# Attention outputs reach the projection through DRAM, with denominators inverted in bulk, and not through transposes

### What does this kernel compute?

```
# x: (8, 1024, 256) f32; 16 heads of 16, 4 heads of K and V, causal
xn = x * rsqrt(mean(x*x, -1) + eps) * norm_w
q, k, v = xn @ w_q, xn @ w_k, xn @ w_v          # split into heads
q, k = q * rf, k * rf                           # rf: rope factor by position and column
p = softmax(where(causal, q k^T / 4, -inf))
s = (p @ v).transpose(0, 2, 1, 3).reshape(b, n, 256)
x = layernorm(x + (x + s @ w_o))
x_scale = max(abs(x).max() / 127, 1e-5)         # one scale over all batches
acc = clip(round(x / x_scale)) @ weight_int8.T
x = layernorm(x + acc * x_scale * weight_scale.T + bias)
```

### What does the change do?

`ps_o` is still copied to `o_sb`, now into one of two buffers, and then stored to DRAM (`store_output`). For each half of the model columns and each 512 query columns, the eight heads' denominators are fetched as 128 rows of 32 (`fetch_denoms`), inverted on VectorE (`invert`) and stored (`store_inverse`); `fetch_outputs` brings the eight heads' outputs into `sT` with the head columns on the partitions, and each row of inverses 16 times into `denom_inv`; GpSimd multiplies the two (`join`). The jobs `out` and `sT` are gone. The last fetch of the last batch brings the denominators themselves, and VectorE inverts and multiplies them. `load_q` now loads one unit at a time, and some steps of other jobs move. Left out below are declarations, reused buffers (`w8_bf` lies in `prob`, one `z` buffer in `sT`) and the removal of what has no use any more.

```diff
-OUT_STEPS = 2, 6
-ST_STEPS = 3, 5, 9, 11
-WO_STEPS = 4, 7, 10, 12
+WO_STEPS = 4, 6, 12, 14
...
-SUMSQ_STEP = 3
-RMS_STEP = 7
-SCALE_STEPS = [8, 9, 14, 16]
+SUMSQ_STEP = 1
+RMS_STEP = 5
+SCALE_STEPS = [9, 11, 14, 16]
+INVERT_STEPS = [22, 31, 45, 5]
+JOIN_STEPS = [28, 40, 1, 10]
 PART_STEPS = [22, 23, 24, 25, 27, 30]
...
-LAST_STEPS = 43, 44, 45, 46
-LAST_JOBS = ("sT", 0), ("wo", 0), ("sT", 1), ("wo", 1)
...
-LN_STEP = 13
+LN_STEP = 15
...
-        o_sb = sb("o_sb", [P, CHUNK])
-        denom_inv = sb("denom_inv", [P, 4, NKV])
-        s_sb = sb("s_sb", [P, TILES, DM])
-        sT = sb("sT", [P, HALVES, 2 * P])
+        o_sb = sb("o_sb", [P, 2, CHUNK])
+        denoms = sb("denoms", [P, 8 * CHUNK // P])
+        denom_inv = sb("denom_inv", [P, CHUNK])
...
+        inverses = nc.dram_tensor("inverses", [8, CHUNK], F32).ap()
+        outputs = nc.dram_tensor("outputs", [2, UNITS, P, SEQ], F32).ap()
...
-            def load_q(half, b):
-                for j, heads in enumerate((slice(0, NKV), slice(NKV, 8))):
-                    load_stack(qst[half], 1 + half, heads, Q_ORDER, b, q_in[2 * half + j])
+            def load_q(u, b):
+                half, j = divmod(u, 2)
+                load_stack(qst[half], 1 + half, slice(NKV * j, NKV * (j + 1)), Q_ORDER, b, q_in[u])
+
+            def store_output(i, b):
+
+                u, c = divmod(i, 2)
+                sp.wait_ge(o_read, b * 8 + i + 1)
+                sp.dma_start(outputs[b % 2, u, :, c * CHUNK:(c + 1) * CHUNK], o_sb[:, i % 2]).then_inc(o_stored[i % 2], 16)
+
+            def heads_of(k, b):
+
+                h, c = divmod(k, 2)
+                return outputs[b % 2, 2 * h:2 * h + 2, :, c * CHUNK:(c + 1) * CHUNK].rearrange("u (j d) n -> (u j) d n", d=VW)
+
+            def fetch_denoms(k, b):
+
+                h, c = divmod(k, 2)
+                sp.wait_ge(o_stored[c], b * 64 + 32 * h + 32)
+                if b or k:
+                    sp.wait_ge(inverse_out, 16 * (b * 4 + k))
+                sp.dma_start(denoms[:, :], heads_of(k, b)[:, DH].rearrange("a (g w) -> a g w", g=16)).then_inc(denoms_in, 16)
+
+            def store_inverse(k, b):
+
+                sp.wait_ge(inverted, b * 4 + k + 1)
+                if b or k:
+                    sp.wait_ge(s_in, 32 * (b * 4 + k))
+                sp.dma_start(inverses.rearrange("a (g w) -> (a g) w", g=16), denoms[:, :]).then_inc(inverse_out, 16)
+
+            def fetch_outputs(k, b, inverse):
+
+                h, c = divmod(k, 2)
+                cols = slice(c * CHUNK, (c + 1) * CHUNK)
+                sp.wait_ge(o_stored[c], b * 64 + 32 * h + 32)
+                if b:
+                    sp.wait_ge(full["wo"], b * 4 - 2 + 2 * c)
+                if b or k:
+                    sp.wait_ge(joined, b * 4 + k)
+                sp.dma_start(sT[:, h, cols], heads_of(k, b)[:, 0:DH]).then_inc(s_in, 16)
+                source = heads_of(k, b)[:, DH:DH + 1]
+                if inverse:
+                    sp.wait_ge(inverse_out, 16 * (b * 4 + k) + 16)
+                    source = inverses.unsqueeze(1)
+                sp.dma_start(denom_inv[:, :], source.broadcast_to([8, DH, CHUNK])).then_inc(s_in, 16)
...
                     wait_apart(sp, pv_done, b * STEPS)
-                load_q(1, b)
+                load_q(2, b)
+                if not first:
+                    store_output(7, b - 1)
+                load_q(3, b)
+                if not first:
+                    fetch_denoms(3, b - 1)
+                if first:
+                    load_x(range(2, NB // 2), x_in)
+                store_output(0, b)
+                if not first:
+                    store_inverse(3, b - 1)
+                    fetch_outputs(3, b - 1, True)
                 load_max(1, b)
                 if first:
-                    load_x(range(2, NB // 2), x_in)
+                    load_x(range(NB // 2, NB), x_in)
+                store_output(1, b)
+                store_output(2, b)
+                fetch_denoms(0, b)
                 load_max(2, b)
-                if first:
-                    load_x(range(NB // 2, NB), x_in)
+                store_inverse(0, b)
                 if not last:
                     store_parts(0, b + 1)
+                store_output(3, b)
+                fetch_outputs(0, b, True)
+                if not last:
                     load_k(b + 1, 1 - par)
                     store_parts(1, b + 1)
-
+                fetch_denoms(1, b)
+                if not last:
                     wait_apart(sp, pv_done, b * STEPS + 2 * UNIT_STEPS)
                     load_q(0, b + 1)
+                store_output(4, b)
+                store_inverse(1, b)
                 load_max(3, b)
+                fetch_outputs(1, b, True)
                 if not last:
                     store_parts(2, b + 1)
+                    load_q(1, b + 1)
+                store_output(5, b)
+                store_output(6, b)
+                fetch_denoms(2, b)
+                if not last:
                     load_max(0, b + 1)
+                store_inverse(2, b)
+                fetch_outputs(2, b, True)
 
             every_batch(sp, batch)
+            store_output(7, NB - 1)
+            fetch_outputs(3, NB - 1, False)
...
-                elif kind == "out":
-
-                    pe.wait_ge(o_read, b * 8 + i + 1)
-                    for t in range(4):
-                        last = pe.transpose(bank_[:, t * P:(t + 1) * P], o_sb[:, t * P:(t + 1) * P], ident[:, :])
-                elif kind == "sT":
-
-
-                    wait_read(pe, "out", 6 if isinstance(b, int) and b == NB - 1 and i < 2 else 7, b)
-                    for h in range(HALVES):
-                        for t in range(2):
-                            last = pe.transpose(bank_[:, (2 * h + t) * P:(2 * h + t + 1) * P],
-                                                s_sb[:, 2 * i + t, h * P:(h + 1) * P], ident[:, :])
                 elif kind == "wo":
-                    wait_read(pe, "sT", i, b)
+
+                    pe.wait_ge(joined, b * 4 + 3 + i // 2 + (b == NB - 1 and i == 3))
                     for t in range(2):
+                        at = (2 * i + t) * P
                         for h in range(HALVES):
-                            last = pe.matmul(bank_[:, t * DM:(t + 1) * DM], (xnT[:, h, i * 2 * P:] if tail else sT[:, h])[:, t * P:(t + 1) * P],
+                            last = pe.matmul(bank_[:, t * DM:(t + 1) * DM], sT[:, h, at:at + P],
                                              w_o_sb[:, h], start=h == 0, stop=h == HALVES - 1)
...
-            job("out", 7, b, 1, ("wo", 1, b))
             pe.wait_ge(bank_read, NB * UNITS * NMB)
-            for i in (2, 3):
-                job("sT", i, b, 1, None, banks_a[i])
-            for i in (2, 3):
-                job("wo", i, b, 1, None, banks_b[i - 2], True)
+            for i in range(4):
+                job("wo", i, b, 1, None, banks_b[i])
 
...
-                elif kind == "sT":
-                    if not tail and not (isinstance(b, int) and b == 0 and i == 0):
-                        act.wait_ge(full["wo"], b * 4 + i)
-                    act.activation(xnT[:, :, i * 2 * P:(i + 1) * 2 * P] if tail else sT[:, :, :], bank_.rearrange("p (h n) -> p h n", h=HALVES),
-                                   ACT.Copy).then_inc(free["sT"], 1)
...
-                if not (isinstance(b, int) and b == 0 and i == 0):
-                    act.wait_ge(full["out"], b * 8 + i)
-                act.activation(o_sb[:, :], ps_o[:, :], ACT.Copy).then_inc(o_read, 1)
+                n = b * 4 + i // 2
+                if n:
+                    act.wait_ge(o_stored[c], 16 * n)
+                act.activation(o_sb[:, i % 2], ps_o[:, :], ACT.Copy).then_inc(o_read, 1)
...
-                elif kind == "out":
-
-                    u, c = divmod(i, 2)
-                    o = bank_.rearrange("p (t j w) -> p t j w", t=4, w=VW)
-                    dve.reciprocal(denom_inv[:, :, :], o[:, :, :, DH]).then_inc(denom, 1)
-                    dve.wait_ge(denom, b * 8 + i + 1)
-                    dst = s_sb[:, 4 * c:4 * c + 4, 4 * DH * u:4 * DH * (u + 1)].rearrange("p t (j d) -> p t j d", d=DH)
-                    dve.tensor_tensor(dst, o[:, :, :, 0:DH], denom_inv[:, :, :].unsqueeze(3).broadcast_to([P, 4, NKV, DH]),
-                                      ALU.mult).then_inc(free["out"], 1)
...
+            def invert(k, b):
+
+                dve.wait_ge(denoms_in, b * 64 + 16 * k + 16)
+                dve.reciprocal(denoms[:, :], denoms[:, :]).then_inc(inverted, 1)
...
-            job("out", 7, b, 1)
+            job("wo", 0, b, 1, banks_b[0])
+            job("wo", 1, b, 1, banks_b[1])
+            dve.wait_ge(s_in, NB * 128)
+            for half in range(2):
+                n = NB * 4 + half
+                at = slice(half * 2 * P, (half + 1) * 2 * P)
+                dve.reciprocal(denom_inv[:, at], denom_inv[:, at]).then_inc(inverted, 1)
+                dve.wait_ge(inverted, n)
```

(77 more changed lines are left out.)

### Where does the old version spend its time?

How to read it: one execution, slowest core, us unless ns; L and a number is a source line. 1 busy time by engine, 2 the same in 40 slices (tenths; PEclk the granted TensorE clock), 3 DMA queues, 4 the chain that set the end, 5 groups by cost and what they waited for, 6 DMA issues and landing times.

```text
span 1246.9 us, 23552 instructions
## 1 busy us (share of the span) xinstructions
PE 1146.2 (92%) x7461; PEld 498.5 (40%) x7461; DVE 1012.1 (81%) x3194; ACT 914.6 (73%) x2134; POOL 421.1 (34%) x631
## 2 busy tenths in 40 slices
PE   5499989999999999999999999999999999988664
PEld 2123433444344434543354434543454335334442
DVE  5588778888888888888888887888888888953898
ACT  4147767788777877687778777787768776876797
POOL 2013432235223521443223522352244321223586
PEclk9569999999999999999999999999999999999665
DMA  3732460305130343006120603033300611000123
GB/s 109 160 52 69 149 128 9 45 2 104 39 53 2 65 78 53 2 14 129 27 28 2 115 28 51 2 68 75 53 2 16 127 30 25 2 2 1 34 102 135
DMA packets 45818, 68.23 MB, mean 55 GB/s; under 512 B 10240, under 2 KB 27392, under 8 KB 45696
## 3 DMA queue, kind: packets, MB, share of 16 engines
q1 hardware_dynamic: 45696, 66.74, 26.1%
HBM read 41.81 MB, written 24.12 MB: 53 GB/s over the span
## 4 chain that ended last, share of the span: by engine, by line
PE 73%; POOL 6%; issue 6%; DVE 5%; DMA 4%; ACT 3%; SPq 2%; POOLq 0%; ACTq 0%; DVEq 0%
PE ps_o L585 21%; PE ps_t L567 19%; PE ps_m L553 18%; PE ps_j L536 4%; PE ps_j L508 3%; POOL qkv L1206 3%; PE ps_j L523 2%; ACT prob L754 2%; PE ps_j L503 2%; DMA scratch<-parts 2%; DMA qst<-max_rows 1%; DVE masked L937 1%; PE ps_j L530 1%; PE ps_j L497 1%; POOL z_rstd L1156 1%
## 5 line engine op out<-in xcount | busy, mean ns | idle before, releaser
L754 ACT ACTIVATE prob<-ps_t 128x512 f32<-128x512 f32 (+3 forms) x1536 | 686.9, 496 | 246.1 <-PE ps_t L567 242.0
L937 DVE CUSTOM_DVE_ANT_0 masked<-ps_m,causal 128x128 bf16<-128x128 f32 (+3 forms) x1024 | 446.9, 486 | 77.2 <-PE ps_m L553 70.3
L567 PE MATMUL ps_t<-qst,kst 99*128 99x512 bf16 (+3 forms) x1536 | 480.0, 330 | 8.4 <-DMA qst<-max_rows 6.5
L553 PE MATMUL ps_m<-kst,qst 96*128 96x512 bf16 (+3 forms) x1536 | 453.4, 336 | 23.8 <-DMA qst<-scratch 18.4
L941 DVE TENSOR_REDUCE maxes<-ps_m 128x1 f32<-128x512 f32 x512 | 331.6, 685 | 54.5 <-PE ps_m L553 49.6
L1171 POOL TENSOR_SCALAR_AFFINE_SELECT prob<-prob 128x512 f32<-128x512 f32 x256 | 163.1, 637 | 583.6 <-ACT prob L754 583.6
L585 PE MATMUL ps_o<-prob,vst 128*32 128x512 f32 (+3 forms) x3072 | 328.6, 500 | 4.0 <-ACT o_sb L763 2.7
L553 PEld LDWEIGHTS ps_m<-kst,qst 96*128 96x128 bf16 x1536 | 140.4, 98 | 285.2 <-DVE maxes L937 92.8
L567 PEld LDWEIGHTS ps_t<-qst,kst 99*128 99x128 bf16 x1536 | 147.8, 98 | 185.4 <-ACT prob L754 109.2
L585 PEld LDWEIGHTS ps_o<-prob,vst 128*32 128x32 f32 x3072 | 61.5, 108 | 130.9 <-issue 84.8
L937 DVE DVE_READ_ACCUMULATOR2_ANT maxes<- 128x1 f32 x1024 | 84.9, 83 | 0.0
(11 more groups left out here) (133 smaller groups left out, 891.4 us busy)
## 6 DMA issues: line engine op xcount, KB each, us to landing
qst<-scratch SPq DMA_DIRECT2D x192, 128.0 KB, 5.6
scratch<-parts SPq DMA_DIRECT2D x15, 768.0 KB, 5.8
rows<-in_L_attn_x_dram SPq DMA_DIRECT2D x8, 1024.0 KB, 8.5
kst<-scratch SPq DMA_DIRECT2D x48, 128.0 KB, 4.3
out_dram<-prob SPq DMA_DIRECT2D x8, 512.0 KB, 2.9
scratch<-parts SPq DMA_DIRECT2D x10, 384.0 KB, 4.0
out_dram<-s_sb SPq DMA_DIRECT2D x4, 512.0 KB, 2.9
out_dram<-resid SPq DMA_DIRECT2D x4, 512.0 KB, 2.9
```

The source lines that it names most:

```text
L553: last = pe.matmul(ps_m[:, g, n * length:(n + 1) * length], qst[u // 2][0:KROWS, NKV * (u % 2) + j, qt * P:(qt + 1) * P], kst[par][0:KROWS ...
L567: pe.matmul(ps_t[:, i % RING, q0:CHUNK], kst[par][:, head, kt * P:(kt + 1) * P], qst[u // 2][:, NKV * (u % 2) + head, c * CHUNK + q0:(c + ...
L754: act.activation(prob[:, n % 3, head, q0:CHUNK], ps_t[:, i % RING, q0:CHUNK], ACT.Exp, scale=DH ** -0.5).then_inc(exped, 1)
L937: last = dve.tensor_tensor_reduce(masked[:, i % 2, m * length:(m + 1) * length], view[:, m, :], causal[:, CHUNK - length:CHUNK], 1.0, NEG, ...
```

### How long did it take before?

| what | value |
|---|---|
| time, median of 3 runs | 1248.49 us |
| profiled execution, its own time | 1249.05 us |
| its span in the profile | 1246.9 us |
| TensorE, VectorE, ScalarE, GpSimd busy | 92%, 81%, 73%, 34% |
| share of the chain that ended last: TensorE / DMA | 73% / 4% |
| mean granted TensorE clock | 0.951 |
| issue to landing, median: a load into `qst` of 128 KB / a store of 512 KB to the output | 5.6 us / 2.9 us |
| last copy of `ps_o` begins / first matmul of the quantised product begins | 1143.19 us / 1161.17 us |

### What did the forecast say?

The prediction took TensorE to bound the kernel in the attention stage: 1248 - 58 (transposes removed) + 18 (waits for late Q) + 6 (output through DRAM at the end) = 1214 us, range 1190 to 1240.

### What happened to the run time?

New time over old: 1.0041, so close to no change.

The changed kernel takes 1253.36 us (median of 20 runs) against 1248.17 us of the kernel before (20 runs): a ratio of 1.0041, with a 95% interval of 1.0025 to 1.0058. It is slower by 0.4%, where 1214 us was forecast. The profiled execution has a span of 1251.7 us, against 1246.9 us.

What follows compares the result with a forecast made beforehand.

Steps and rivals of the forecast that it cites:

- That TensorE bounds the stage, and what is removed counts: Attention stage: TensorE is the bound, so removing 48 transposes a batch saves 7.2 us each, about 58 us in eight.
- That Q would be late by 2 to 3 us a batch, 18 us in all: Next batch's Q loads: a store and three fetches go ahead, so TensorE waits 2 to 3 us a batch, about 18.
- That the way through DRAM adds 6 us at the end: End of attention: the last output goes to DRAM and back, landings of 2 to 3 us each, adding about 6 us.
- The way to the other side that the prediction named: SyncE's queue: Q loads or maxima rows over 8 us late every batch, about 1262 us; slower by over 1%: 0.08.

### Why was the prediction wrong?

The forecast was a gain of 34 us: 58 from transposes that TensorE no longer does, less 18 for late Q loads and 6 at the end. The kernel became 5 us slower. The path and the place of the wait were foreseen; all three sizes were wrong, and came out as about 41, 35 and 10 us.

**Main cause.** The new transfers stand on SyncE's queue between the next batch's K store and its Q loads, and they make Q late: TensorE waits 23.1 us for it in the first seven batches and runs slower behind each wait. With those transfers moved behind the Q loads, and only what depends on them put later as well, the kernel took 1221.2 us in place of 1253.4. Three transfers of the same size put into the kernel before, with all transposes kept and nothing reading the data, raised it from 1245.5 (its median beside the experiments) to 1276.9 us. With the transfers ahead of it, the store of the next Q takes 8.7 to 9.0 us from issue to the loads that wait for it, and without them 6.4 to 6.5 us.

**That TensorE bounds the stage, and what is removed counts.** Right in kind, too large in size. With the removal alone, and the new way of the output left out, the first seven batches took 34.0 us less and the last 6.8 us less: 41 us, some 3 of which is projection work that moved behind the attention, where the prediction had 58. The step that failed is the price: it took the 7.2 us a batch that the profile counts for the groups of transposes as the gain, and 4.9 us came in the seven batches. Such a group's busy time overlaps with the matmuls around it: four transposes are counted as 0.60 us, and the matmul behind them starts 0.44 us after them. The 96 groups of four in the whole run come to 58 us by the first figure and, by an estimate, to 42 us by the second. In the seven batches TensorE's whole busy time fell by 35.7 us with the removal alone and its idle time grew by 1.7, so little of the gain was lost to waits. The sizes are those of single executions: by the medians, 1245.5 and 1213.2 us, the removal gave 32.3 us, where these two executions differ by 37.1 in their spans.

**That Q would be late by 2 to 3 us a batch, 18 us in all.** The place and the wait were right (23.1 us in seven batches, 3.3 each), the price was not. Between the changed kernel and the one with the transfers behind the Q loads, the waits for Q differ by 18.2 us and the seven batches by 33.2. TensorE stands idle there for 17.2 us more in all, and the same 5933 matmuls keep it busy for 16.1 us longer. In the batch shown in the trace TensorE stands idle for 2.95 us at full clock and then finds the granted clock at 0.89 and 0.77 in two stretches of 5 us, which is 1.7 us of work, and eight matmuls that take 1.07 us take 1.93. With the transfers behind the Q loads the wait there is 0.89 us and the clock stays at 1.00. The step that failed here: the prediction priced only the wait, and the half-rate stretches, one behind each of the seven waits, nearly doubled it.
**Why the transfers reach Q although DMA is not full.** The DMA engines are busy for a third of the time on average, and the prediction's profile showed them at a little over a quarter. That average says nothing of the stretch from the K store to the Q loads, where 768 KB of K loads, 768 KB of Q store and now another 768 KB share them. Q had about no slack there: with the three transfers added to the kernel before, a Q store about 2.3 us slower raised the waits for Q from 2.2 us to 20.7 in seven batches. The Trainium skill's page "DMA: Bandwidth & Descriptors", section "Queues, rings and completion order", says that each DMA engine takes the descriptors of a ring in their order, though a later one may finish its write before an earlier one. The trace agrees as far as it goes: 8.97 us for the Q store with the three ahead of it, 6.46 us with the same three behind the Q loads. Whether the 2.5 us come from the order on the one queue or from sharing the engines was not tried, and is not shown.

**That the way through DRAM adds 6 us at the end.** It added 10.2 us: 28.2 us from the last copy of `ps_o` to the first product matmul, against 18.0. The forecast counted landings alone; the way out and back took 7.5 us. Left out were the two reciprocals of 128x256 on VectorE at 1.75 us each, since the last denominators come repeated and are not inverted as rows of 32, and projection work that used to stand inside the last batch: with no transfers and no inversions at all that stage still took 21.2 us, 3.2 of the 10.2 us.

**The sum.** The first seven batches gain 34.0 us by the removal and lose 34.0 us to the new way, 33.2 of it by the place of its transfers: 942.38 us in both kernels, equal to the last digit by chance. The last batch, which has no next Q to load, keeps 5.4 us, and the end loses 10.2. That is the measured 5 us. Of the 39 us by which the forecast was off, the price of the transposes makes about 17, the late Q about 17 and the end 4.

The way to the other side that the prediction named, Q loads over 8 us late in every batch, was the right one with the wrong threshold: with 17 of its 58 us missing and the clock falling after each wait, 3.3 us a batch were enough to use up the gain.

### What carries over to other kernels?

When a change adds transfers to a queue, look at which load on it is last to land before TensorE needs it, and put the new ones behind that load: here the new way of the output cost the seven batches 34 us with its transfers ahead of the Q loads and about 1 us with them behind. Price a wait of TensorE with the clock that follows it, by the granted clock of the windows behind such a wait in the trace at hand. And price matmuls that go by the distance from their start to the start of the next one, not by the busy time of their group, which overlaps with its neighbours: here 0.44 us against 0.60.

### What did the runs show of the hardware?

VectorE's reciprocal costs far more per column than the reduction to maxima: 128x32 takes 345 ns and 128x256 takes 1746 ns, so (1746 - 345) / 224, about 6.25 ns for each further column, where the maximum over 512 columns took 685 ns in all. Inverting denominators before they are repeated, as 128 rows of 32, keeps this off the path in the batches: with the transfers behind the Q loads, the seven batches took 909.15 us with these inversions and 908.42 without. The last batch, which inverts them repeated, pays 3.5 us.
